# Attention loop in batches of three, three and two key chunks, with six score banks and one value accumulator

## The edit

The 512 batches of two chunks become 384, in the pattern 3, 3, 2, twelve to each block. Scores get six banks; the sixth, `ps5`, is also the bank of the jobs (`pm`), which now run right behind the scores of a two-chunk batch, when that bank holds no scores. `w32` and `wlo` get six slots in place of four. One accumulator of values is left: VectorE copies it to `at32` at the end of each block (`values_out`) and multiplies there later, in place, at batch 5 of the next block. The buffer of rounded weights (`qb`) has one half in place of two, and some buffers lie elsewhere. The matmuls of a chunk are the same.

```diff
-NBT = NIT // 2
...
+BATCH = []
+for _n in range(NBK):
+    _it = _n * NRC
+    for _k in range(12):
+        BATCH.append((_it, 2 if _k % 3 == 2 else 3))
+        _it += BATCH[-1][1]
+NBT = len(BATCH)
+OF = [t for t, (_, _m) in enumerate(BATCH) for _i in range(_m)]
...
-JOB_AFTER = {}
+JOB_AT = {}
 for _p in range(1, NP):
     _jobs = [("q", _p, k) for k in range(4)] + [("mt", _p), ("mb", _p)]
     for _k, _j in enumerate(_jobs):
-        JOB_AFTER[64 * (_p - 1) + 20 + 4 * _k] = _j
+        JOB_AT[48 * (_p - 1) + 3 * (5 + _k) + 2] = _j
 for _k in range(16):
-    JOB_AFTER[64 * 7 + 6 + 3 * _k] = ("w", _k // 2, _k % 2)
-JOB_NO = {j: i for i, j in enumerate(FIRST + [JOB_AFTER[t] for t in sorted(JOB_AFTER)])}
+    JOB_AT[48 * 7 + 3 * _k + 2] = ("w", _k // 2, _k % 2)
+JOB_NO = {j: i for i, j in enumerate(FIRST + [JOB_AT[t] for t in sorted(JOB_AT)])}
+
...
+def jobs_before(t):
+
+    return len(FIRST) + sum(1 for u in JOB_AT if u < t)
...
-        w32 = alloc(p2, "w32", [128, 4, 1024], F32)
-        wlo = alloc(p2, "wlo", [128, 4, 1024], BF16)
-        qb = alloc(p2, "qb", [128, 2, 4096], F8)
+        w32 = alloc(p2, "w32", [128, 6, 1024], F32)
         sums = alloc(p2, "sums", [128, 512], F32)
         rbc = alloc(p2, "rbc", [128, 512], F32)
         at32 = alloc(p2, "at32", [128, 512], F32)
         ahl = alloc(p2, "ahl", [128, 4, 2, 128], BF16)
+        wlo = alloc(p2, "wlo", [128, 6, 1024], BF16)
+        qb = alloc(p2, "qb", [128, 4096], F8)
         ps = [psum(p2, f"ps{i}") for i in range(4)]
         psm = psum(p2, "psm")
-        av1 = psum(p2, "av1")
-        av0 = psum(p2, "av0")
-        pm = psum(p2, "pm")
-    av = [av0, av1]
+        av = psum(p2, "av")
+        ps += [psum(p2, f"ps{i}") for i in range(4, 6)]
+    pm = ps[5]
...
-        def job(kind, p=0, k=0):
+        def job(kind, p=0, k=0, t=None):
             j = (kind, p, k)[:{"q": 3, "w": 3, "mt": 2, "mb": 2}.get(kind, 1)]
-            if j not in job_bank:
-
+            if t is not None:
+
+                te.wait_ge(a_e, 2 * BATCH[t][0])
+            elif j not in job_bank:
...
-            if it >= 2:
-                te.wait_ge(a_e, 2 * (it - 1))
+            t = OF[it]
+            i = it - BATCH[t][0]
+            if t and i < 2:
+                te.wait_ge(a_e, 2 * (BATCH[t - 1][0] + i) + 2)
+            elif i == 2:
+
+                last = t - 1 if t == 0 or BATCH[t - 1][1] == 3 else t - 2
+                if t:
+                    te.wait_ge(a_e, 2 * BATCH[last][0] + 6)
+                if t == 0 or jobs_before(t) > jobs_before(last):
+                    te.wait_ge(v_ms, jobs_before(t))
             h, q = hb[:, p % 2], qq[p % 2]
             for j, (hl, ql) in enumerate(((0, 0), (0, 1), (1, 0))):
                 for hx in range(2):
-                    mm = te.matmul(ps[2 * (it % 2) + hx][:],
+                    mm = te.matmul(ps[2 * i + hx][:],
...
         def value(it, w, vl, first=False, last=False):
-            n, rc, v = it // 32, it % 32, vv[(it // 128) % 2]
+            rc, v = it % 32, vv[(it // 128) % 2]
 
             for g in range(4):
-                te.matmul(av[n % 2][32 * g:32 * g + 32, :], v[:, vl, rc, 32 * g:32 * g + 32],
-                          w[g // 2], start=(first and rc == 0), stop=(last and rc == 31),
-                          tile_position=(0, 32 * g))
+                mm = te.matmul(av[32 * g:32 * g + 32, :], v[:, vl, rc, 32 * g:32 * g + 32],
+                               w[g // 2], start=(first and rc == 0),
+                               stop=(last and rc == 31), tile_position=(0, 32 * g))
+            return mm
 
         def batch(t):
-            n, its = t // 16, (2 * t, 2 * t + 1)
-            whi = [[w16[:, it % 4, 1024 * hx + 1:1024 * (hx + 1):2] for hx in range(2)]
+            n, its = t // 12, range(BATCH[t][0], sum(BATCH[t]))
+            whi = [[w16[:, it % 6, 1024 * hx + 1:1024 * (hx + 1):2] for hx in range(2)]
                    for it in its]
-            wl = [[wlo[:, it % 4, 512 * hx:512 * (hx + 1)] for hx in range(2)] for it in its]
-            if t % 16 == 0 and n >= 2:
-                te.wait_ge(v_at, n - 1)
-            if t % 64 == 0:
-                te.wait_ge(d_vt[(t // 64) % 2], 32 * (t // 128 + 1))
+            wl = [[wlo[:, it % 6, 512 * hx:512 * (hx + 1)] for hx in range(2)] for it in its]
+            if t % 12 == 0 and n:
+                te.wait_ge(v_ae, n)
+            if t % 48 == 0:
+                te.wait_ge(d_vt[(t // 48) % 2], 32 * (t // 96 + 1))
             for i, it in enumerate(its):
                 te.wait_ge(a_e, 2 * it + 2)
                 value(it, whi[i], 0, first=True)
                 value(it, whi[i], 1)
             for i, it in enumerate(its):
                 te.wait_ge(v_wl, it + 1)
-                value(it, wl[i], 0, last=True)
-            if t % 16 == 0 and n:
+                mm = value(it, wl[i], 0, last=True)
+            if t % 12 == 11:
+                mm.then_inc(t_al, 1)
+            if t % 12 == 0 and n:
                 te.wait_ge(v_sm, n)
             for i, it in enumerate(its):
                 for g, w in enumerate((whi[i][0], wl[i][0], whi[i][1], wl[i][1])):
...
                                    tile_position=(0, 32 * g))
             mm.then_inc(t_av, 1)
 
-        scores(0)
-        scores(1)
+        for it in range(3):
+            scores(it)
         for t in range(NBT):
             if t + 1 < NBT:
-                scores(2 * t + 2)
-                scores(2 * t + 3)
+                for it in range(BATCH[t + 1][0], sum(BATCH[t + 1])):
+                    scores(it)
+                if t + 1 in JOB_AT:
+                    job(*JOB_AT[t + 1], t=t + 1)
             batch(t)
-            if t in JOB_AFTER:
-                job(*JOB_AFTER[t])
...
-                if it >= 4:
-                    ac.wait_ge(t_av, it // 2 - 1)
-                ac.activation(w32[:, it % 4, 512 * hx:512 * (hx + 1)],
-                              ps[2 * (it % 2) + hx][:], AFT.Exp,
+                if it >= 6:
+                    ac.wait_ge(t_av, OF[it - 6] + 1)
+                ac.activation(w32[:, it % 6, 512 * hx:512 * (hx + 1)],
+                              ps[2 * (it - BATCH[OF[it]][0]) + hx][:], AFT.Exp,
...
-                    if u == 4 and c >= 2:
-                        ac.wait_ge(o_wq[c % 2], 16 * (c // 2))
-                    ac.activation(qb[:, c % 2, (u - 4) * 1024:(u - 3) * 1024], buf, AFT.Sign,
+                    if u == 4 and c:
+                        ac.wait_ge(o_wq, 16 * c)
+                    ac.activation(qb[:, (u - 4) * 1024:(u - 3) * 1024], buf, AFT.Sign,
...
         def low(it):
-            k = it % 4
+            k = it % 6
             v.wait_ge(a_e, 2 * it + 2)
-            if it >= 4:
-                v.wait_ge(t_av, it // 2 - 1)
+            if it >= 6:
+                v.wait_ge(t_av, OF[it - 6] + 1)
             v.tensor_tensor(wlo[:, k, :], w32[:, k, :], w16[:, k, 1::2],
                             ALU.subtract).then_inc(v_wl, 1)
 
         def sums_out(n):
-            v.wait_ge(t_av, 16 * n + 16)
+            v.wait_ge(t_av, 12 * n + 12)
             v.tensor_copy(sums[:], psm[:]).then_inc(v_sm, 1)
 
         def recips(n):
...
+        def values_out(n):
+            v.wait_ge(t_al, n + 1)
+            if n:
+                v.wait_ge(g_ah, n)
+            else:
+
+                for k in range(4):
+                    v.wait_ge(d_hs[k], 16 * stored_before(64 + k))
+            v.tensor_copy(at32[:], av[:]).then_inc(v_ae, 1)
+
         def normed(n):
             v.wait_ge(d_rb, 32 * (n + 1))
-            if n:
-                v.wait_ge(g_ah, n)
-            v.tensor_tensor(at32[:], av[n % 2][:], rbc[:],
-                            ALU.mult).then_inc(v_at, 1)
+            v.drain()
+            v.tensor_tensor(at32[:], at32[:], rbc[:], ALU.mult).then_inc(v_at, 1)
 
         for t in range(NBT):
-            n, bt = t // 16, t % 16
-            low(2 * t)
-            low(2 * t + 1)
+            n, bt = t // 12, t % 12
+            if t in JOB_AT:
+                job(*JOB_AT[t])
+            low(BATCH[t][0])
+            low(BATCH[t][0] + 1)
+            if n and bt == 0:
+                values_out(n - 1)
+            if BATCH[t][1] == 3:
+                low(BATCH[t][0] + 2)
             if n and bt == 0:
                 sums_out(n - 1)
             if n and bt == 3:
                 recips(n - 1)
-            if n and bt == 7:
+            if n and bt == 5:
                 normed(n - 1)
-            if t - 1 in JOB_AFTER:
-                job(*JOB_AFTER[t - 1])
+        values_out(NBK - 1)
```

More of the change, by code:

```diff
@@ L145, in build_program @@
     bd = alloc(at, "bd", [128, 4, NP, 128], BF16)
-    hst = alloc(at, "hst", [128, 4, 2, 512], BF16)
     with ExitStack() as p1:
@@ L156, in build_program @@
         bdf = alloc(p1, "bdf", [128, 2, NP, 128], F32)
+        hst = alloc(p1, "hst", [128, 4, 2, 512], BF16)
         pth = [psum(p1, f"pth{i}", BF16, 1024) for i in range(2)]
@@ L186, in build_program @@
```

(25 more changed lines are left out.)

## The computation

```python
h = jnp.einsum('bse,end->bsnd', x, proj_weight)
q = jnp.einsum('bsnd,ndh->bsnh', h, attn_weight)
scores = jnp.einsum('bsnh,brnh->bsnr', q, h) / head_dim
w = jax.nn.softmax(scores, axis=-1)
v = jnp.einsum('brnd,ndh->brnh', h, value_weight)
attn_out = jnp.einsum('bsnr,brnh->bsnh', w, v)
...
return attn_out @ out_w.T + out_b
...
x = x + _L0_attn_ref(_layernorm(x), ...)
x = x + _L0_ffn_ref(_layernorm(x), ...)     # bitlinear gate, up, silu, product, bitlinear down
```

## The kernel as it stood

| | before |
|---|---|
| median of 3 runs | 3098.64 us (3097.43 to 3247.3) |
| the profiled execution's own time | 3100.24 us |
| its span, slowest core | 3098.7 us (others from 3090.1) |
| TensorE matmul busy | 2997.2 us (97%) |
| TensorE weight load busy | 1277.0 us (41%) |
| VectorE busy | 2036.2 us (66%) |
| ScalarE busy | 1861.3 us (60%) |
| GpSimd busy | 279.8 us (9%) |
| chain that ended last | TensorE 90%, VectorE 4%, ScalarE 2% |
| granted TensorE clock, stretch 1000 to 1600 us | 1.00 |

### Its profile

How to read it: one execution, slowest core, us unless ns; L and a number is a source line. 1 busy time by engine, 2 the same in 40 slices (tenths; PEclk the granted TensorE clock), 3 DMA queues, 4 the chain that set the end, 5 groups by cost and what they waited for, 6 DMA issues and landing times.

```text
span 3098.7 us, 77547 instructions; the slowest of 8 cores (3090.1 to 3098.7 us)
## 1 busy us (share of the span) xinstructions
PE 2997.2 (97%) x29229; PEld 1277.0 (41%) x29229; DVE 2036.2 (66%) x2421; ACT 1861.3 (60%) x2762; POOL 279.8 (9%) x249
## 2 busy tenths in 40 slices
PE   4999999999999999999999999999999999999998
PEld 2444433333333333333333333333444444444444
DVE  5556458778778778777777897788555354344452
ACT  3466558888888888888888767766222122122221
POOL 3000000000000000000000250001000000000000
PEclk8999999999999999999999999999999999999999
DMA  4577841242142141241332300111300100100000
GB/s 143 168 267 266 253 109 50 77 104 61 58 105 76 50 128 46 64 117 50 88 86 68 112 9 16 63 44 42 116 21 21 41 21 21 41 21 28 35 8 21
DMA packets 141609, 241.41 MB, mean 78 GB/s; under 512 B 100800, under 2 KB 100928, under 8 KB 135872
## 3 DMA queue, kind: packets, MB, share of 16 engines
q1 hardware_dynamic: 129088, 194.50, 21.4%
q0 software_dynamic: 12160, 41.95, 3.9%
HBM read 177.31 MB, written 42.07 MB: 71 GB/s over the span
## 4 chain that ended last, share of the span: by engine, by line
PE 90%; DVE 4%; ACT 2%; issue 2%; DMA 1%; SPq 0%; DVEq 0%; ACTq 0%; POOL 0%; POOLq 0%
PE ps L569 22%; PE av L582 22%; PE ph L547 11%; PE pf_g L668 7%; PE pf_d L701 7%; PE pf_u L676 7%; PE psm L606 7%; PE pf_d L635 5%; DVE wlo L951 3%; ACT f_gT L822 1%; ACT w L765 1%; PE pm L510 1%; DMA msks<-msk 1%; PE pth L485 0%; PE ptl L488 0%
## 5 line engine op out<-in xcount | busy, mean ns | idle before, releaser
L951 DVE TENSOR_TENSOR wlo<-w 128x1024 bf16<-128x1024 f32 x1024 | 1266.9, 1275 | 368.3 <-ACT w L765 364.6
L765 ACT ACTIVATE w<-ps,cb 128x512 f32<-128x512 f32 x2048 | 1242.6, 694 | 324.2 <-PE ps L569 314.6
L569 PE MATMUL ps<-qq,hb 64*128 64x512 bf16 x6144 | 755.6, 379 | 2.1 <-ACT w L765 1.5
L582 PE MATMUL av<-w,vv 128*32 128x512 bf16 x8192 | 563.8, 393 | 2.0 <-issue 2.0
L569 PEld LDWEIGHTS ps<-qq,hb 64*128 64x128 bf16 x6144 | 258.1, 94 | 471.1 <-issue 239.8
L809 ACT ACTIVATE f_sg<-pf_g,f_sc 128x512 f32<-128x512 f32 x128 | 87.9, 687 | 599.1 <-PE pf_g L668 599.0
L582 PE MATMUL av<-wlo,vv 128*32 128x512 bf16 x4096 | 323.3, 378 | 14.2 <-DVE wlo L951 10.5
L606 PE MATMUL psm<-w,onesb 128*32 128x512 bf16 x2048 | 329.1, 394 | 0.3 <-DVE sums L956 0.2
L582 PEld LDWEIGHTS av<-w,vv 128*32 128x32 bf16 x8192 | 173.5, 95 | 343.5 <-issue 221.0
L606 PE MATMUL psm<-wlo,onesb 128*32 128x512 bf16 x2048 | 307.7, 379 | 0.0
L668 PE MATMUL pf_g<-f_wg,f_xT 128*128 128x512 fp8e4 x1024 | 243.6, 381 | 1.4 <-ACT f_xT L798 1.4
(11 more groups left out here) (129 smaller groups left out, 2328.5 us busy)
## 6 DMA issues: line engine op xcount, KB each, us to landing
raw<-wgT SPq DMA_DIRECT2D x16, 2048.0 KB, 11.2
raw<-wuT SPq DMA_DIRECT2D x16, 2048.0 KB, 10.7
raw<-wdT SPq DMA_DIRECT2D x16, 2048.0 KB, 11.3
xa<-x_full SPq DMA_DIRECT2D x32, 512.0 KB, 11.9
h_d<-hst POOLq DMA_DIRECT2D x48, 256.0 KB, 8.6
hb<-h_d SPq DMA_DIRECT2D x6, 2048.0 KB, 10.6
rbc<-rc_d SPq DMA_DIRECT2D x64, 128.0 KB, 4.3
at_d<-ahl POOLq DMA_DIRECT2D x32, 256.0 KB, 2.9
```

What stands on the lines that cost most here:

```text
L569: mm = te.matmul(ps[2 * (it % 2) + hx][:], h[64 * hx:64 * hx + 64, hl, rc * 128:(rc + 1) * 128], q[64 * hx:64 * hx + 64, ql, sc * 512:(sc ...
L582: te.matmul(av[n % 2][32 * g:32 * g + 32, :], v[:, vl, rc, 32 * g:32 * g + 32], w[g // 2], start=(first and rc == 0), stop=(last and rc == ...
L765: ac.activation(w32[:, it % 4, 512 * hx:512 * (hx + 1)], ps[2 * (it % 2) + hx][:], AFT.Exp, bias=cb[:, p % 2, 2 * sc + hx:2 * sc + hx + 1] ...
L951: v.tensor_tensor(wlo[:, k, :], w32[:, k, :], w16[:, k, 1::2], ALU.subtract).then_inc(v_wl, 1)
```

## A guess before measuring

The prediction took TensorE to bound the kernel where the change acts: 128 fewer batches x 0.30 us of turns = 38 us, so 3098.6 - 38 = 3060 us, range 3036 to 3086, with the additions off TensorE's path.

## Measured

New time over old: 0.9898, so faster.

The changed kernel takes 3067.86 us (median) against 3098.64 us, a ratio of 0.9898 with a 95% interval of 0.9885 to 0.991: 28 to 36 us faster, about 31. The profiled execution took 3064.86 us, with a span of 3063.3 us.

The account below looks back on a forecast made before the run.

Parts of the forecast that it names:

- 128 fewer pairs of turns: TensorE in attention: 512 - 384 = 128 batches fewer, each with two turns, at 0.30 us: 38 us less.
- the turns are TensorE's own time: Attention batches: TensorE goes from scores to values and back, the remaining 0.24 us of a 3.32 us batch, on its path.
- The price of a pair of turns: Two turns per batch on TensorE: 0.24 us left after the steps, 0.17 to 0.31 us possible, 0.30 us taken.
- A uniform step of 0.22 us: TensorE's matmuls, four side by side: eight took 0.44 us; a batch's 14 steps take 3.08 us.
- What is added lies off TensorE's path: VectorE's copy of the values per block and a job before its batch work; waits at 31 block ends possible, but smaller.
- ScalarE's work still fits: ScalarE in attention: eight chunks' exponentials and two weight pieces take 12.2 us, against 13.3 us before and 13.0 us after.
- The way to slower: One of two ScalarE weight pieces per eight chunks enters TensorE's path: 121 us back, about 3181 us; slower by over 2%: 0.09.

## Looking back

### Why the prediction was right, and which term was mis-sized

The prediction forecast 38 us less, all from 128 fewer pairs of turns of TensorE between scores and values; the kernel became about 31 us faster, inside the range. The main cause of the outcome is this one: a pair of turns costs 0.21 us, and 128 fewer are 26 us. The trace, in which the gain is 35 us, puts most of the rest down to fewer delays in the value stretches.

- **That the turns are TensorE's own time, hidden in its busy share.** Right. Scores of two and three chunks took 1.401 and 2.049 us, values with sums 1.915 and 2.822 us, which leaves 0.105 + 0.101 us that no chunk accounts for. With 255 pairs of turns added and the same batches, whole executions became about 48 us slower, and the median span of cores 0 to 3 by 52 us (3110.3 against 3058.4 us). With over a thousand alternations added between values and sums, which share the tile shape of 32 columns, the time stayed at 3062 to 3064 us. What sets a turn apart is thus not the bank or the weights; scores use 64-row tiles and values 32-column tiles, and that is the difference which is left. Changes from and to 128x128 tiles fit this: a job of three such matmuls between scores and values takes 0.754 us, 0.11 more than its three steps, while changes of bank and operands among 128x128 tiles in the feed-forward part leave no remainder. No run changed the shape by itself. The Trainium skill, in "TensorEngine Tiling (Array Packing)", section "Key Properties" under "Tiling Modes", says that changing the tiling mode, not just the tile, drains TensorE. These runs agree, at 0.10 us a change; the page gives no price.

- **The price of a pair of turns, 0.30 us.** This is the mis-sized term: the pair measured 0.21 us. A uniform step of 0.22 us for a batch's 14 steps left 0.24 us for the pair; the prediction went up to 0.30 because no weights were loaded for 0.46 and 0.42 us around the turns. That idle time of the weight loads is mostly not lost time: only 0.10 us of each is left over in the stretch, for the last matmuls still run under it (in the batch that the prediction read, those of the scores to 1304.05 us by the profile, and the next weight load starts at 1303.98). The step, too, is not uniform: a further chunk adds 0.648 us of scores in three steps of 0.216, and 0.907 us of values and sums in four of 0.227. The batch of two that takes 3.32 us thus has 6 x 0.216 + 8 x 0.227 = 3.11 us of steps, and 0.21 us is left. With 0.21 us the sum would have been 128 x 0.206 = 26 us. A better reading than a step from rounded starts is the difference of two stretches that differ by one chunk, or, in one trace only, many stretches averaged.

- **What is added lies off TensorE's path.** Added are a copy of the values per block on VectorE, since one accumulator is left in place of two, and jobs ahead of VectorE's work on a batch. Right for the changed kernel, and only because of its longer batches. The wait list of its slowest core shows no wait on the copied accumulator (one other core has one, of 1.0 us). With all batches of two and everything else of the change kept, the kernel took 3147.7 us, some 50 us more than before. There TensorE waited 21.4 us for VectorE's copy of the one accumulator, up to 1.7 us at a block's start. With the two accumulators given back as well it took about 3110 us, so the one accumulator costs about 38 us with batches of two. The other 12 us, of which the trace has 9, go with waits on `wlo` behind jobs, which in the new order VectorE does before the batch's subtractions: the delays of over 0.3 us that stand behind a job add up to 21.0 us there, against 3.0 us in the kernel before and 2.7 us in the changed kernel. The third chunk of scores gives VectorE 0.65 us more before TensorE needs the copy, and the batch in front is longer too. So the batches of three pay twice: they save 26 us of turns, and they hide about 50 us that the one accumulator and the moved jobs cost with batches of two.

- **That ScalarE's work still fits (12.2 us in the 13.0 us of eight chunks).** Right. TensorE waited for exponentials 0.7 us before values and 0.9 us before scores over the whole attention. The way to slower, one piece of weights per eight chunks on TensorE's path, did not occur.

- **The rest.** The trace's two spans differ by 35 us, the medians by 31, and the turns are 26. The prediction had no such further gain, which made up for part of the price that it set too high; that the sum came out so close is in part luck. Some 7 us of it are fewer delays: value stretches over 0.3 us longer than their median went from 41 (24.9 us) to 18 (18.0 us). Of the 41, 25 (10.5 us) stand in the batch right behind VectorE's multiplication of the accumulator, of the 18 there are 10 (8.3 us); the others are scattered. TensorE's wait lists do not show the gain (10.3 us on `wlo` before, 13.6 us after); the lengths of the stretches do. What made the delays fewer was not tried apart.

### What to carry to other kernels

Count the changes between tile shapes on TensorE, not only its matmuls: a busy share of 97% can hold them, and longer runs of one shape take them out. Price them by stretches of different length in the trace. When the room for longer runs is taken from a double buffer, check that the longer run itself covers the wait that the lost buffer brings; here one accumulator and the moved jobs without the longer batches were 50 us slower than the kernel before.

### What was not expected of the hardware

A change between 64-row tiles and 32-column tiles costs about 0.10 us each way, after a stretch of 0.56 us as after one of 2.82 us, at a granted clock of 1.00 (2.4 GHz). Back and forth between two PSUM banks and two sets of weights within one tile shape costs nothing that these runs can show (2.83 us against 2.82 for four alternations more). TensorE's busy share shows none of it: 97% before and after.
